# 32 streamed columns a weight pair, and small elementwise steps moved from VectorE to GpSimd, in a recurrence and selective-scan kernel

**Trace summary.** How to read it: one execution, slowest core, us unless ns; L and a number is a source line. 1 busy time by engine, 2 the same in 40 slices (tenths; PEclk the granted TensorE clock), 3 DMA queues, 4 the chain that set the end, 5 groups by cost and what they waited for, 6 DMA issues and landing times.

```text
span 846.3 us, 31822 instructions; the slowest of 8 cores (841.1 to 846.3 us)
## 1 busy us (share of the span) xinstructions
PE 688.5 (81%) x13498; PEld 565.5 (67%) x13498; DVE 565.1 (67%) x1687; ACT 404.3 (48%) x1659; POOL 358.7 (42%) x599
## 2 busy tenths in 40 slices
PE   0689888888888888888899996877787879886687
PEld 0678777777777777777777784646455456563456
DVE  5755444444444444444446643899999999999992
ACT  1433444444444443333333332665776767666662
POOL 2766511211211211211211110298697687785830
PEclk9987999999999999999989955989999999999999
DMA  8100000000000000000000000278544445453200
GB/s 257 63 4 3 3 3 4 4 4 4 3 3 4 3 5 3 3 5 3 3 4 4 4 3 0 71 221 249 152 155 92 161 134 153 155 136 118 54 29 28
DMA packets 8594, 48.91 MB, mean 58 GB/s; under 512 B 2084, under 2 KB 3588, under 8 KB 5508
## 3 DMA queue, kind: packets, MB, share of 16 engines
q1 hardware_dynamic: 7556, 46.56, 18.4%
q10 hardware_dynamic: 896, 0.33, 0.2%
HBM read 45.27 MB, written 1.61 MB: 55 GB/s over the span
## 4 chain that ended last, share of the span: by engine, by line
PE 38%; DVE 26%; ACT 16%; issue 14%; DMA 3%; POOL 1%; DVEq 0%; SPq 0%; ACTq 0%; POOLq 0%
PE ps L1299 14%; PE ps L1307 11%; DVE arena L879 9%; DVE arena L876 8%; DVE ps L704 6%; PE ps L1318 5%; ACT h_terms L981 4%; ACT h_factors L986 3%; ACT h_factors L983 2%; ACT ps L967 2%; PE ps L1341 2%; DMA wh_parts<-b_by_state 2%; ACT ps L965 2%; DMA arena<-wh 2%; PE ps L1281 1%
## 5 line engine op out<-in xcount | busy, mean ns | idle before, releaser
L1299 PE MATMUL ps<-h_parts,wh_parts 128*128 128x24 f16 x4704 | 221.0, 186 | 0.9 <-DVE h_parts L743 0.8
L470 POOL TENSOR_SCALAR h_terms<-h_terms 128x12 f32<-128x12 f32 x196 | 49.7, 253 | 348.3 <-DVE h_terms L745 348.3
L1307 PE MATMUL ps<-h_parts,wh_parts 128*128 128x24 f16 (+1 forms) x4704 | 195.6, 177 | 0.0
L1299 PEld LDWEIGHTS ps<-h_parts,wh_parts 128*128 128x128 f16 x4704 | 165.4, 97 | 1.3 <-DVE h_parts L743 1.2
L1307 PEld LDWEIGHTS ps<-h_parts,wh_parts 128*128 128x128 f16 x4704 | 162.7, 97 | 0.0
L704 DVE TENSOR_TENSOR_SCAN ps<-rz_factors,ps 128x36 f32<-128x36 f32 (+1 forms) x392 | 86.2, 220 | 91.3 <-PE ps L1307 90.6
L1458 PE MATMUL ps<-arena,ident 128*128 128x196 f32 (+1 forms) x512 | 146.6, 419 | 0.6 <-DVE arena L888 0.6
L978 ACT ACTIVATE n_factors<-ps 128x12 f32<-128x12 f32 x196 | 37.7, 192 | 216.7 <-DVE ps L704 216.7
L1114 ACT ACTIVATE ps<-arena,abias,a 128x390 f32<-128x390 f32 x128 | 85.9, 676 | 45.9 <-DVE arena L879 26.4
L743 DVE TENSOR_TENSOR_SCAN h_parts<-h_factors,h_terms 128x36 f16<-128x36 f32 x196 | 47.2, 241 | 78.5 <-ACT h_factors L986 78.5
L1458 PEld LDWEIGHTS ps<-arena,ident 128*128 128x128 f32 x512 | 85.9, 192 | 19.1 <-DVE arena L888 0.9
(11 more groups left out here) (220 smaller groups left out, 1123.4 us busy)
## 6 DMA issues: line engine op xcount, KB each, us to landing
wh_parts<-b_by_state SPq DMA_DIRECT2D x8, 1568.0 KB, 6.3
arena<-b_by_image SPq DMA_DIRECT2D x16, 784.0 KB, 9.6
wx_sb<-b_by_state SPq DMA_DIRECT2D x7, 1568.0 KB, 7.9
wx_sb<-wx SPq DMA_DIRECT2D x3, 576.0 KB, 15.0
arena<-wh SPq DMA_DIRECT2D x3, 576.0 KB, 14.3
x_sb<-x_seq SPq DMA_DIRECT2D x3, 392.0 KB, 7.1
wx_sb<-b_by_state SPq DMA_DIRECT2D x2, 392.0 KB, 6.6
wx_sb<-b_by_state SPq DMA_DIRECT2D x1, 784.0 KB, 9.6
```

Source lines behind the costliest of these rows:

```text
L1299: pe.matmul(copies(t, gate, m, LOW_COPIES)[:, :, :, S_HIGH], wh_parts[:, 1, gate, k, m * 128:(m + 1) * 128], h_parts[:, k * B:(k + 1) * B, ...
L1307: mm = pe.matmul(copies(t, gate, m, n)[:, :, :, S_LOW:S_HIGH + 1], wh_parts[:, 0, gate, k, m * 128:(m + 1) * 128], h_parts[:, k * B:(k + 1 ...
```

**Starting point.**

| what | value |
|---|---|
| median of 3 runs | 849.82 us (848.33 to 853.35) |
| profiled execution, its time and its span | 848.08 us, 846.3 us |
| recurrence, first to last step | about 42 to 512 us |
| one step at granted clock 1.00 (near 458 us), at 0.50 (500.02 to 502.76 us) | 2.36 us, 2.74 us |
| granted clock, 50 to 100 us; 100 to 400 us; 400 to 450 us; 450 to 500 us; 500 to 520 us | 0.83; 1.00; 0.93; 0.87; 0.50 |
| VectorE busy, 580 to 620 us, 740 to 780 us | 39.49 us, 39.52 us of 40 |
| GpSimd busy, 580 to 620 us, 740 to 780 us | 33.05 us, 29.76 us of 40 |
| ScalarE busy, 580 to 620 us | 28.34 us of 40 |
| GpSimd product of 128x588 values (L506, 746.38 us) | 1.43 us |
| ScalarE copy of 128x588 values (L1094, 542.04 us) | 0.69 us |
| VectorE idle before L876 at 560.45 us, released by ScalarE | 1.06 us |

**Computes.**

```python
def step(h, xz):                                   # block 1, 196 steps
    h_z, h_r, h_n = jnp.split(h @ Wh.T + bh, 3, axis=-1)
    x_z, x_r, x_n = jnp.split(xz, 3, axis=-1)
    z = sigmoid(x_z + h_z); r = sigmoid(x_r + h_r)
    ncand = tanh(x_n + r * h_n)
    h_new = (1.0 - z) * ncand + z * h
...
x = x + hs @ Wp.T                                  # then block 2 on gn(x)
xh, z = split(gn(x) @ in_proj_w.T); xc = silu(depthwise_conv3x3(xh) + conv_b)
dts, Bs, Cs = split(einsum('bkdl,kcd->bkcl', xs, x_proj_w))   # xs: four directions
dts = softplus(einsum('bkrl,kdr->bkdl', dts, dt_projs_w) + dt_projs_b)
def step(h, inp):                                  # 196 steps, 16 states a channel
    h = h * exp(d_t[..., None] * As) + (d_t * u_t)[..., None] * B_t
    y = einsum('bkcn,bkn->bkc', h, C_t)
y = layernorm(sum of the four directions) * out_norm_g + out_norm_b
x = x + (y * silu(z)) @ out_proj_w.T
```

**Patch.** Each weight pair of the recurrence streams 32 columns in place of 24: eight copies of the four images' columns (six before), or four copies of two values each (three before). The copies lie 48 columns apart, and the sums and the last z tile move within their banks. The two subtractions of the log remainder go to GpSimd (but for the first round), with a ScalarE copy in place of the addition of -1; the first pair's normalisation and gate go to GpSimd too. In the first round the residual of the next round comes before the second drive, and the half-tile projection and padding of the second pair come after the first projections of B and C. Two later steps move by one group.

```diff
-SUM_AT = 448
-Z_LAST_AT = 52
-COPY_PITCH = 64
-LOW_COPIES, HIGH_COPIES = 6, 3
+SUM_AT = 432
+Z_LAST_AT = 36
+COPY_PITCH = 48
+LOW_COPIES, HIGH_COPIES = 8, 4
...
 GpSimd
+            def normed(i):
+                pool.wait_ge(s["rstd2_step"], i * 3 + 3)
+                pool.tensor_tensor(ysq, yc, rs, ALU.mult).then_inc(s["norm_step"], 1)
+            def gated(i):
+                pool.wait_ge(s["affine_done"], i * 2 + 2)
+                pool.wait_ge(s["silu_done"], 2)
+                pool.tensor_tensor(yc, ysq, z_out[i], ALU.mult).then_inc(s["gated"], 1)
+            def log_parts(P):
+                pool.wait_ge(s["soft_step"], P * 4 + 4)
+                pool.tensor_tensor(soft, lnp, soft, ALU.subtract).then_inc(s["rest_ready"], 1)
+                pool.wait_ge(s["rest_ready"], P + 1)
+                pool.tensor_tensor(lnp, log_rounded, soft, ALU.subtract).then_inc(s["log_ready"], 1)
...
                     for g in range(GRP):
+                        if head and (st, g) == (0, 1):
+                            resid_of(P1, n1)
                         if not (head and st == g == 0):
                             drive(P, st, g, ...)
+                        if not head and (st, g) == (2, 2):
+                            normed(i - 1)
+                        if not head and (st, g) == (2, 7):
+                            gated(i - 1)
...
-                        if g == 4:
+                        if g == 4 and not (head and st == 0):
                             resid_of(P1, n1)
...
+                        if g == 10:
+                            log_parts(P1)
                         if g == 11:
                             for n in (2, 3):
                                 delta_step(n, P1, ...)
...
 VectorE
-            log_parts(0)
+            dve.wait_ge(s["soft_step"], 4)
+            dve.tensor_tensor(soft, lnp, soft, ALU.subtract).then_inc(s["rest_ready"], 1)
+            dve.wait_ge(s["rest_ready"], 1)
+            dve.tensor_tensor(lnp, log_rounded, soft, ALU.subtract).then_inc(s["log_ready"], 1)
...
-                        if (st, g) == (2, 1) and not head:
-                            normed(i - 1)
-                        if (st, g) == (2, 5) and not head:
-                            gated(i - 1)
-                        if g == 7 and not (last and st == K4 - 1):
-                            log_parts(i * K4 + st + 1)
...
 ScalarE
             pad_whole(1, 1)
-            pad_halves(1, 1)
...
             def logarithm(P):
-                act.wait_ge(s["soft_step"], P * 3 + 2)
+                act.wait_ge(s["soft_step"], P * 4 + 2)
                 act.activation(log_rounded, lnp, ACT.Ln).then_inc(s["soft_step"], 1)
+                act.activation(lnp, lnp, ACT.Copy, bias=-1.0).then_inc(s["soft_step"], 1)
...
-                            if (st, g) == (2, 2):
+                            if (st, g) == (2, 3):
                                 affine(i - 1)
...
             read_bc(0, 0, True)
+            pad_halves(1, 1)
             softplus(0, 0, 0, True)
...
 TensorE
-            state_proj(1)
+            state_whole_proj(1)
...
-                            if (st, g) in ((2, 6), (3, 4), (3, 6)):
+                            if (st, g) in ((2, 7), (3, 4), (3, 6)):
                                 out_proj(i - 1, ...)
...
             for part in range(2):
                 bc_proj(0, 0, part)
+            state_halves_proj(1)
 
             dt_proj(0, 0, 0)
```

More of the change, by code:

```diff
@@ L854, in _ @@
             dve.tensor_tensor(view(hb[0]), dux(du[0]), view(b_chunk[0][:, 0:GC]), ALU.mult).then_inc(s["first_drive"], 1)
[L856 to L865, removed]
             def scan(st, g, hf, G):
@@ L1091, in rounded @@
             def rounded(P):
-                act.wait_ge(s["soft_step"], P * 3 + 1)
+                act.wait_ge(s["soft_step"], P * 4 + 1)
                 act.activation(lnp, soft, ACT.Copy, bias=1.0).then_inc(s["soft_step"], 1)
             def logarithm(P):
-                act.wait_ge(s["soft_step"], P * 3 + 2)
+                act.wait_ge(s["soft_step"], P * 4 + 2)
                 act.activation(log_rounded, lnp, ACT.Ln).then_inc(s["soft_step"], 1)
+                act.activation(lnp, lnp, ACT.Copy, bias=-1.0).then_inc(s["soft_step"], 1)
             def decays(P, st, g, hf, H, early=False):
@@ L1405, in conv_halves, with state_whole_proj @@
                 mm.then_inc(s["conv2_done"], 1)
-            def state_proj(i):
+            def state_whole_proj(i):
                 pe.wait_ge(s["xhat_even"], i + 1)
@@ L1410, in state_proj, with state_halves_proj @@
                 in_proj_whole(i, IN_WHOLE[i], 0, s["state_whole"])
+            def state_halves_proj(i):
                 in_proj_halves(i, IN_HALVES[i], 0, s["state_halves"])
-            state_proj(0)
+            state_whole_proj(0)
+            state_halves_proj(0)
             pe.wait_ge(s["tap_diag_ready"], 9)
             conv_halves(0)
-            state_proj(1)
+            state_whole_proj(1)
             def bc_proj(i, k, bc):
@@ L1547, in pair @@
                         if not head:
-                            if (st, g) in ((0, 4), (1, 5), (2, 6), (3, 4)) and ahead:
+                            if (st, g) in ((0, 4), (1, 5), (2, 7), (3, 4)) and ahead:
                                 pe.wait_ge(s["dt_read"], P1 * 4 + 4)
```

**Estimate beforehand.** The prediction took the recurrence's chain of 196 steps, then VectorE without gaps from about 566 to 829 us, to bound the time. It summed 849.8 - 14.5 + 2 - 1 - 4 = 832 us, range 825 to 841 us.

**Outcome.** New time over old: 0.9842, so faster.

The changed kernel takes 837.18 us (median of 5 runs; lowest 835.49) against 849.77 us before, 12.6 us less: ratio 0.9842, 95% interval 0.9813 to 0.9872. Two of the five runs, at 851.77 and 857.98 us, fell in a slower state in which the four cores of one die have a lower granted clock (0.86 to 0.93 against 0.98 to 0.99); the ratio leaves them out, and the other three have a median of 836.11 us. Its profiled execution took 835.49 us with a span of 833.8 us.

The account below looks back on a forecast made before the run.

Parts of the forecast that it names:

- VectorE sets the pace of the scan stage: Scan stage: from about 566 to 829 us VectorE works without gaps, so whatever leaves it there shortens the end.
- 14.5 us of log remainder, normalisation and gate: Scan stage: log steps, first pair's normalisation and gate leave VectorE, together 15.4 us, or about 14.5 us with their overlap.
- 2 us for new stalls: Scan stage: 2 us allowed as loss, as ScalarE gains eight copies of about 0.7 us next to other work.
- 1 us from the first round: Start of scan stage: net gain 1 us from the earlier residual, the earlier first projection and the added copy.
- VectorE's 1.06 us wait for ScalarE: Start of scan stage: the earlier residual takes away a ScalarE wait that cost VectorE 1.1 us.
- 0.9 us gained by the earlier projection: Start of scan stage: the first projection moves up by about 0.9 us.
- 1 us lost to the copy in the first log chain: Start of scan stage: the copy put into the first log chain gives about 1 us back.
- 32 columns should cost almost nothing at full clock: Recurrence: 4-column pairs follow each other no faster than 24-column ones, so 32 columns should cost almost nothing.
- 4 us gained in the recurrence: Recurrence: 4 us counted as gain, because more streamed columns may hold the clock.
- up to 7 us: Recurrence: about 18 steps run at half clock, 0.38 us each; holding the clock gains up to 7 us.
- The prediction's rival: Recurrence: eight more columns cost 3.3 ns in some 33 chained pairs, losing 21 us, total about 857; chance of slower 0.04.

**Why the time came within the range although one step had the wrong sign.**

**The main cause, right: VectorE sets the pace of the scan stage, and work that leaves it shortens the end in full.** The prediction took 14.5 us of log remainder, normalisation and gate off it, added 2 us for new stalls and counted 1 us from the first round: 13.5 us. The stage went from 280.45 to 264.0 us, 16.45 us less. The profile accounts for it: the four operations were busy for 6.0 + 5.4 + 2.2 + 1.8 = 15.4 us (about 14.9 us without their overlap with their neighbours), and VectorE's waits ahead of its forward scans fell from 1.7 to 0.5 us, together 16 to 16.6. With the two log subtractions alone put back on VectorE the stage took 276.05 us, so they are 12.05 us of it; how the rest divides between normalisation, gate and the first round's order was read from the traces, not run apart.

**The 1 us from the first round came as the wait that went.** VectorE's 1.06 us wait for ScalarE at 560.45 us is gone. The other two terms, 0.9 us gained by the earlier projection and 1 us lost to the copy in the first log chain, cancel in the sum, and neither shows apart: from the recurrence to the first scan it is 38.45 us, and 38.3 us with the 32 columns alone in the old order.

**The 2 us for new stalls were not needed.** GpSimd took over 16 operations of about 1.43 us and VectorE waited for it 0.5 us in the stage, once, in the first round, where it had waited 0.57 us before. ScalarE's extra copies made no wait for VectorE there either.

**The step that failed: "32 columns should cost almost nothing at full clock", with 4 us gained in the recurrence.** The recurrence became 5.95 us longer. The 32 columns alone, put into the kernel of before, made the whole kernel 4.0 us slower (ratio 1.0047, 1.0029 to 1.0065) and its recurrence as long as the changed kernel's, 472.45 us; with 24 columns put back into the changed kernel the recurrence took 466.85 us. A step at full clock went from 2.36 to 2.42 us; over 195 intervals that is 195 x 0.06 = 11.7 us (11.2 us by the mean steps from 100 to 400 us, 2.355 and 2.413 us). The clock did hold at 1.00 to the recurrence's last steps, as hoped, and by difference this gave back 11.7 - 5.95 = 5.8 us (5.3 by the means), inside the "up to 7 us". So the clock's worth was sized well and the columns' price was not. The prediction's rival, 3.3 ns in each of some 33 chained pairs and 21 us in all, had the sign right; the runs put the price at about half of it, in the low-weight pairs alone.

That more columns as such hold the clock is not shown. With the same 32 columns, but the low products written side by side, the granted clock over the recurrence was 0.91 (median of eight cores, one run), below the 0.96 of the kernel before with its 24 columns and the 1.00 of the changed kernel.

**Why the price was missed.** The prediction compared pairs of 4 columns with pairs of 24 and concluded that columns are hidden behind a pair's own minimum. That holds for pairs that write adjacent values: the nine pairs of the last z tile, eight of them with 32 columns, take 0.23 us, where they took 0.24 with 24 (457.07 to 457.31 us in the trace of before). The low-weight pairs write one value to each gate slot, three or four values apart, and for them 24 columns lay within the minimum (nine pairs in 0.23 us) and 32 beyond it (0.26 us). The kernel before showed this where its clock was at half; TensorE's timeline there:

```profile
495.38 0.52 PE L1299 MATMUL ps<-h_parts,wh_parts 128*128 128x24 f16 x9
495.72 0.40 PE L1307 MATMUL ps<-h_parts,wh_parts 128*128 128x24 f16 x9
...
496.27 0.38 PE L1325 MATMUL ps<-h_parts,wh_parts 128*128 128x24 f16 x9
496.52 0.64 PE L1341 MATMUL ps<-arena,wp_sb 128*128 128x48 f32 x2
```

All three groups have nine pairs of 24 columns (the last pair of L1307 and of L1325 has fewer). From start to start, those with single strided values (L1299) take 0.34 us, those that write two neighbours (L1307) 0.26 us, to 495.98, and those that write four neighbours (L1325) 0.25 us. L1299 and L1325 stream the same kind of single strided input, so the difference is on the writing side. Two runs, one execution each, confirm it at full clock: with 24 columns in the passes that write single values (and in the last z tile) and 32 in the high-weight passes the step is 2.36 us; with 32 columns everywhere but the low products written side by side (the low half left out of the gates) it is 2.36 us too.

The Trainium skill, "SBUF — State Buffer", section "Door 1: The DMA port swizzle", says that PSUM has lines of 8 bytes, two fp32 values, and that non-contiguous PSUM access slows matmuls. This trace agrees for single values at a stride (0.34 us for nine pairs of 24 columns at half clock), but not for pairs of neighbours, which lie three or four values apart too and are hardly slower (0.26 us) than four neighbours (0.25 us); there the measurement decides.

The Trainium skill, "TensorE: Matmul & The Clock Gate", section "Wait — 56ns, not 53.3ns?", puts the least distance of two matmuls at about 25 ns, with 32 columns as its example. The pairs that write neighbours agree (0.23 us for nine is 25.6 ns); the strided ones of 32 columns stay above that distance, with 0.26 us for nine or 28.9 ns.

**The range held because the errors partly cancelled:** the stage gave 3 us more than counted, the recurrence 10 us less (5.95 lost where 4 were to be gained), which puts the sum 7 us above the forecast. The measured 837.2 us is 5.2 us above the forecast 832, inside 825 to 841; the stretches, medians of eight cores of one execution, add up to 10.65 us less where the slowest core's time fell by 12.6. That the total lay inside the range is luck in this part: the forecast had the recurrence's sign wrong.

**What to carry to other kernels.**

Where one engine has no idle time through a stage, moving its small operations to an engine with slack can pay their whole duration (12.05 of 12.4 us for the log subtractions here), and their busy time sizes it. Extra streamed columns were free here only while a pair stayed under its minimum, and that depended on how the result is written: read the cost of a pass from a stretch at half clock, where what is hidden at full clock can be seen. Of a change with several parts, give each stage its own before-and-after length; a net gain hid a loss of 6 us here, and with 24 columns in the strided passes and the last z tile, and 32 in the high-weight passes, a single run took 829.3 us.

**What the runs showed of the hardware that was not expected.**

With equal weights, columns and order, writing the low products side by side shortened the step from 2.42 to 2.36 us, yet the granted clock then dropped to half again and again (0.87 to 1.00 over the 40 us stretches from 100 to 460 us on one core, 0.91 over the whole recurrence, against 1.00), and the recurrence took 469.9 us. Why the clock falls there stays open; no run took it apart.

A VectorE subtraction with both inputs in SBUF took 0.77 us in most rounds, but 2.40 us in the first of the kernel that had the log remainder back on VectorE, and the normalisation of the kernel before, of the same size, took 2.2 us, both while GpSimd formed a drive. On all eight cores of these two traces, no such operation of the scan stage took over 0.79 us unless a GpSimd operation ran beside it. So about 3 us of the 15.4 us that left VectorE were such waiting (an estimate: 15.4 us less 16 times 0.77 us). The scans and the multiplications by C, with one input in PSUM, kept their 0.96 and 0.97 us throughout. The Trainium skill, "GPSIMD Engine Reference", section "1. Specifications", says that GpSimd shares SBUF interfaces with VectorE and contends with VectorE operations that have two SBUF inputs; these durations agree with it.
